# Reordered gathers, scatters and expert stages in a top-k expert kernel

### What does this kernel compute?

```python
scores = (jnp.tanh(xf @ gate_w.T) + 1.0) * 0.5
vals, idx = jax.lax.top_k(scores.T, k)             # k = 512, n = 8 experts
kept_w, flat_idx = vals.T, idx.T.reshape(-1)
y = xf[flat_idx].reshape(k, n, d)
y = _layernorm(y, ln_gamma, ln_beta)
h = jnp.einsum('knd,nfd->knf', y, fc1s) + b1s
h = jax.nn.gelu(h, approximate=True)
o = jnp.einsum('knf,ndf->knd', h, fc2s) + b2s
o = o * kept_w[:, :, None]
out = xf.at[flat_idx].add(o.reshape(k * n, d))     # result: x + out
```

### Which lines change?

GpSimd's list changes from whole experts (four gathers of one, four scatters of another) to gathers in threes and fours between the scatters; the first scatter stands behind 15 gathers where it stood behind 16. On TensorE `fc1`, `fc2` and the next expert's `turn` follow one expert at a time, without the halves of `fc1` of two experts interleaved. The index products of experts 2 and 3 are one group of matmuls, and those of experts 4 to 7 one group, behind expert 0's `fc2`. VectorE's one-hot and index steps move to match; the one-hot buffers hold all eight experts.

```diff
@@ buffers
-        hot_b = sb("hot_b", [P, HOT, BW, B], F16)
-        hot_a = sb("hot_a", [P, HOT, AW, B], F16)
-        hot_id = sb("hot_id", [P, HOT, AW, B], F16)
+        hot_b = sb("hot_b", [P, E, BW, B], F16)
+        hot_a = sb("hot_a", [P, 2, AW, B], F16)
+        hot_id = sb("hot_id", [P, E, AW, B], F16)
@@ -294,11 +295,12 @@
                 pool.tensor_tensor(pg[:, hs, ONE], var[:, hs], half[:, hs], ALU.pow).then_inc(rstd_ready, 1)
             pool.wait_ge(table_out, 16 * NC)
 
-            def gather(e):
-                pool.wait_ge(idx_ready, e + 1)
-                if e >= 3:
-                    pool.wait_ge(gathered[e % 2], ((e - 1) // 2) * (16 * KT))
-                for j in range(KT):
+            def gather(e, tiles):
+                if tiles[0] == 0:
+                    pool.wait_ge(idx_ready, e + 1)
+                    if e >= 3:
+                        pool.wait_ge(gathered[e % 2], ((e - 1) // 2) * (16 * KT))
+                for j in tiles:
                     pool.indirect_dma_start(zg[:, e, j, :], None, table,
                                             bass.IndirectOffsetOnAxis(ap=idx[:, e, j:j + 1], axis=0)
                                             ).then_inc(gathered[e % 2] if e else gathered_0[j // 2], 16)
@@ -314,13 +316,24 @@
                     pool.indirect_dma_start(out, bass.IndirectOffsetOnAxis(ap=idx[:, e, j:j + 1], axis=0),
                                             o[:, e, j, :], None, compute_op=ALU.add).then_inc(scattered, 16)
 
-            ahead = 4
-            for e in range(ahead):
-                gather(e)
-            for e in range(E):
+            for e in range(3):
+                gather(e, range(KT))
+            gather(3, range(0, 3))
+            scatter(0)
+            gather(3, range(3, 4))
+            gather(4, range(0, 3))
+            scatter(1)
+            gather(4, range(3, 4))
+            gather(5, range(0, 2))
+            scatter(2)
+            gather(5, range(2, 4))
+            gather(6, range(0, 1))
+            scatter(3)
+            gather(6, range(1, 4))
+            scatter(4)
+            gather(7, range(KT))
+            for e in range(5, E):
                 scatter(e)
-                if e + ahead < E:
-                    gather(e + ahead)
 
         @blk.scalar
         def _(act):
@@ -543,18 +556,21 @@
             slots(slice(0, 1))
             dve.wait_ge(iota_ready, 3)
 
+            def hot_digits(e):
+
+                dve.tensor_tensor(hot_a[:, e % 2], slot_a[:, e, None, :].to_broadcast([P, AW, B]), iota_a[:],
+                                  ALU.is_equal).then_inc(hot_dv, 1)
+                dve.tensor_tensor(hot_b[:, e], slot_b[:, e, None, :].to_broadcast([P, BW, B]), iota_b[:],
+                                  ALU.is_equal).then_inc(hot_ready, 1)
+
+            def hot_tokens(e):
+                dve.wait_ge(hot_dv, e + 1)
+                dve.tensor_tensor(hot_id[:, e], hot_a[:, e % 2], token[:, None, :].to_broadcast([P, AW, B]),
+                                  ALU.mult).then_inc(hot_ready, 1)
+
             def one_hots(e):
-
-                u = e % HOT
-                if e >= HOT:
-                    dve.wait_ge(idx_mm, e - HOT + 1)
-                dve.tensor_tensor(hot_a[:, u], slot_a[:, e, None, :].to_broadcast([P, AW, B]), iota_a[:],
-                                  ALU.is_equal).then_inc(hot_dv, 1)
-                dve.tensor_tensor(hot_b[:, u], slot_b[:, e, None, :].to_broadcast([P, BW, B]), iota_b[:],
-                                  ALU.is_equal).then_inc(hot_ready, 1)
-                dve.wait_ge(hot_dv, e + 1)
-                dve.tensor_tensor(hot_id[:, u], hot_a[:, u], token[:, None, :].to_broadcast([P, AW, B]),
-                                  ALU.mult).then_inc(hot_ready, 1)
+                hot_digits(e)
+                hot_tokens(e)
 
             def indices(e, at=0):
 
@@ -600,49 +616,41 @@
 
             one_hots(0)
             slots(slice(1, E))
+            hot_digits(1)
             indices(0)
-            one_hots(1)
+            hot_tokens(1)
             one_hots(2)
+            one_hots(3)
             indices(1)
-            one_hots(3)
+            one_hots(4)
+            norm(0, 0, first[0])
             indices(2)
-            norm(0, 0, first[0])
             affine(0, 0, first[0])
-            indices(3)
+            indices(3, AW)
             norm(0, 0, first[1])
             affine(0, 0, first[1])
-            one_hots(4)
             one_hots(5)
+            one_hots(6)
+            one_hots(7)
             norm(1, 1)
-            indices(4)
-            affine(1, 1)
             dve.wait_ge(b2_in, 16)
             finish(0, 0)
-            norm(2, 0)
-            indices(5)
+            affine(1, 1)
             finish(0, 1)
-            affine(2, 0)
-            one_hots(6)
-            one_hots(7)
-            norm(3, 1)
-            finish(1, 0)
-            indices(6)
-            finish(1, 1)
-            affine(3, 1)
-            indices(7, AW)
+            for e in range(BATCH, E):
+                indices(e, (e - BATCH) * AW)
 
             def expert(e, u):
-                norm(e + 2, u)
+                norm(e + 1, 1 - u)
                 finish(e, 0)
+                affine(e + 1, 1 - u)
                 finish(e, 1)
-                affine(e + 2, u)
-
-            with dve.Fori(1, E // 2 - 1, 1) as i:
-                for u in range(2):
-                    expert(i * 2 + u, u)
-            for e in (E - 2, E - 1):
-                for h in range(2):
-                    finish(e, h)
+
+            with dve.Fori(0, E // 2 - 1, 1) as i:
+                for u in (1, 0):
+                    expert(i * 2 + 2 - u, u)
+            for h in range(2):
+                finish(E - 1, h)
 
         @blk.tensor
         def _(pe):
@@ -773,13 +781,13 @@
 
 
                 if e >= HOT:
-                    pe.wait_ge(idx_ready, e + n - HOT)
+                    pe.wait_ge(idx_ready, HOT)
                 pe.wait_ge(hot_ready, 2 * (e + n))
-                u, r = e % HOT, e % HOT * BW
+                r = e % HOT * BW
                 for t in range(B):
                     mm = pe.matmul(ps_idx[r:r + n * BW, 0:n * AW],
-                                   hot_b[:, u:u + n, :, t].rearrange("p e b -> p (e b)"),
-                                   hot_id[:, u:u + n, :, t].rearrange("p e a -> p (e a)"),
+                                   hot_b[:, e:e + n, :, t].rearrange("p e b -> p (e b)"),
+                                   hot_id[:, e:e + n, :, t].rearrange("p e a -> p (e a)"),
                                    start=(t == 0), stop=(t == B - 1))
                 mm.then_inc(idx_mm, n)
 
@@ -822,45 +830,30 @@
             compact(0)
             keep_warm(5, ps_f[FC - 1])
             compact(1)
-            keep_warm(3, ps_f[FC - 1])
-            compact(2)
-            keep_warm(3, ps_f[FC - 1])
-            compact(3)
+            keep_warm(2, ps_f[FC - 1])
+            compact(2, 2)
+            turn(0, 0, first[0])
             keep_warm(1, ps_f[FC - 1])
-            turn(0, 0, first[0])
-            keep_warm(2, ps_f[FC - 1])
             fc1(0, 0, early, first[0])
             turn(0, 0, first[1])
             fc1(0, 0, late, first[0])
             fc1(0, 0, range(FC), first[1])
-            compact(4)
-            compact(5)
             pe.wait_ge(w2_in, 16)
             fc2(0, 0, 0)
             turn(1, 1)
             fc2(0, 0, 1)
-            fc1(1, 1, early)
-            turn(2, 0)
-            fc1(1, 1, late)
-            fc1(2, 0, early)
-            fc2(1, 1, 0)
-            compact(E - 2, 2)
-            fc2(1, 1, 1)
-            turn(3, 1)
-
-            def expert(e, u, more_z=True):
-                fc1(e, u, late)
-                fc1(e + 1, 1 - u, early)
-                for h in range(2):
-                    fc2(e, u, h)
-                if more_z:
-                    turn(e + 2, u)
-
-            with pe.Fori(1, E // 2 - 1, 1) as i:
-                for u in range(2):
-                    expert(i * 2 + u, u)
-            expert(E - 2, 0, more_z=False)
-            fc1(E - 1, 1, late)
+            compact(BATCH, BATCH)
+
+            def expert(e, u):
+                fc1(e, u, range(FC))
+                fc2(e, u, 0)
+                turn(e + 1, 1 - u)
+                fc2(e, u, 1)
+
+            with pe.Fori(0, E // 2 - 1, 1) as i:
+                for u in (1, 0):
+                    expert(i * 2 + 2 - u, u)
+            fc1(E - 1, 1, range(FC))
             for h in range(2):
                 fc2(E - 1, 1, h)
 
```

More of the change, by code:

```diff
@@ L41 @@
 HOT = 4
+BATCH = 4
 WARM = 10
```

### What does the profiler show before the change?

One profiled execution on the slowest core, in us unless ns is written; L12 is line 12 of the kernel. 1 busy time (PEld: TensorE's weight loads), 2 busy tenths in 40 slices (PEclk: granted clock), 3 DMA queues, 4 the chain that ended last, 5 costly groups with the idle time before them and its releaser, 6 DMA issues.

```text
span 182.1 us, 2734 instructions
## 1 busy us (share of the span) xinstructions
PE 129.4 (71%) x845; PEld 88.0 (48%) x845; DVE 85.4 (47%) x327; ACT 51.8 (28%) x137; POOL 100.6 (55%) x86
## 2 busy tenths in 40 slices
PE   7996999222258879999999999999199299700000
PEld 2242677111123547689849958658048247700000
DVE  1677366877777884381694264170240433300000
ACT  3022577388880000050071050533023061100000
POOL 4000257633024057776087787787787766666660
PEclk9999999965556965588799789999969999965555
DMA  3999974524702802224034254345335241424240
GB/s 102 382 309 312 444 260 130 151 81 116 132 4 87 161 17 66 57 51 122 1 41 74 62 69 67 104 39 109 44 30 117 32 41 20 39 18 37 20 35 8
DMA packets 21340, 18.19 MB, mean 100 GB/s; under 512 B 1745, under 2 KB 18513, under 8 KB 21201
## 3 DMA queue, kind: packets, MB, share of 16 engines
q1 hardware_dynamic: 15360, 13.57, 24.9%
q0 software_dynamic: 5632, 4.36, 18.9%
q10 hardware_dynamic: 336, 0.12, 0.2%
HBM read 11.59 MB, written 6.46 MB: 99 GB/s over the span
## 4 chain that ended last, share of the span: by engine, by line
PE 33%; POOL 31%; issue 18%; DVE 8%; ACT 2%; DMA 2%; ACTq 1%; POOLq 1%; DVEq 0%
POOL out L314 23%; POOL zg L302 7%; PE pair L780 6%; PE quad L653 3%; PE bank L653 3%; PE quad L803 3%; PE quad L661 2%; PE pair L725 2%; DMA out<-xTs,idx 2%; PE bank L816 2%; ACT junk L370 2%; PE quad L725 2%; PE bank L711 1%; PE bank L713 1%; PE pair L750 1%
## 5 line engine op out<-in xcount | busy, mean ns | idle before, releaser
L314 POOL DMA_INDIRECT out<-xTs,idx x32 | 50.9, 1589 | 19.9 <-issue 8.5
L384 ACT ACTIVATE hT<-quad,pf 128x512 f32<-128x512 f32 x32 | 21.7, 688 | 79.2 <-PE quad L803 79.2
L302 POOL DMA_INDIRECT zg<-gather_table,idx x32 | 31.2, 976 | 17.7 <-issue 9.4
L803 PE MATMUL quad<-yT,w1t 128*128 128x512 f32 (+1 forms) x72 | 33.4, 605 | 0.6 <-DVE yT L585 0.4
L816 PEld LDWEIGHTS bank<-w2t,hT 128*128 128x128 f32 x256 | 31.8, 202 | 3.4 <-issue 3.4
L816 PE MATMUL bank<-w2t,hT 128*128 128x128 f32 (+1 forms) x256 | 32.4, 286 | 0.0
L282 POOL TENSOR_TENSOR res<-xa,pg 128x512 f32<-128x512 f32 x8 | 9.4, 1183 | 22.8 <-DVE pg L479 22.8
L803 PEld LDWEIGHTS quad<-yT,w1t 128*128 128x128 f32 x72 | 14.5, 217 | 13.7 <-issue 12.0
L577 DVE TENSOR_SCALAR zn<-zg 128x128 f32<-128x128 f32 (+1 forms) x32 | 9.9, 378 | 21.1 <-DMA zg<-gather_table,idx 21.0
L780 PEld LDWEIGHTS pair<-hot_id,hot_b 128*32 128x32 f16 (+1 forms) x224 | 14.7, 157 | 4.8 <-DVE hot_id L556 2.7
L780 PE MATMUL pair<-hot_id,hot_b 128*32 128x16 f16 (+1 forms) x224 | 15.3, 218 | 1.7 <-DVE hot_id L556 1.7
(11 more groups left out here) (135 smaller groups left out, 166.0 us busy)
## 6 DMA issues: line engine op xcount, KB each, us to landing
gather_table<-pg SPq DMA_DIRECT2D x4, 552.0 KB, 6.2
xTs<-in_xT SPq DMA_DIRECT2D x8, 256.0 KB, 5.3
xa<-in_x SPq DMA_DIRECT2D x4, 512.0 KB, 7.9
w1t<-in_fc1T SPq DMA_DIRECT2D x8, 256.0 KB, 3.0
w2t<-in_fc2T SPq DMA_DIRECT2D x1, 2048.0 KB, 10.9
out<-res SPq DMA_DIRECT2D x4, 512.0 KB, 3.3
b2t<-in_b2s SPq DMA_DIRECT2D x1, 512.0 KB, 11.4
zg<-gather_table,idx POOLq DMA_INDIRECT x32, 2.6
```

The costliest lines, as they stand in the source:

```text
L302: pool.indirect_dma_start(zg[:, e, j, :], None, table, bass.IndirectOffsetOnAxis(ap=idx[:, e, j:j + 1], axis=0)).then_inc(gathered[e % 2] ...
L314: pool.indirect_dma_start(out, bass.IndirectOffsetOnAxis(ap=idx[:, e, j:j + 1], axis=0), o[:, e, j, :], None, compute_op=ALU.add).then_inc ...
L384: act.activation(hT[:, u, c, :], ps_f[c], ACT.Gelu_apprx_tanh, bias=pf[:, bass.ds(e * FC + (B1S_ + c), 1)]).then_inc(gelu_ready, 1)
L803: mm = pe.matmul(ps_f[c][:, cs], w1t[:, u, c * P:(c + 1) * P], yT[:, u, cs], start=True, stop=True)
```

### How long did it take before?

| | before |
|---|---|
| median of 3 runs (lowest, highest) | 184.94 us (183.22, 185.11) |
| time of the profiled execution, its span | 183.88 us, 182.1 us |
| TensorE matmul busy (PE) | 129.4 us, 71% |
| GpSimd busy (POOL) | 100.6 us, 55% |
| VectorE busy (DVE) | 85.4 us, 47% |
| ScalarE busy (ACT) | 51.8 us, 28% |
| 32 gathers, line 302, on GpSimd | 31.2 us, 976 ns each |
| 32 scatters, line 314, on GpSimd | 50.9 us, 1589 ns each |
| chain that ended last, by engine | PE 33%, POOL 31%, issue 18%, DVE 8% |

### Did it help?

Change in run time: -3.1%.

The kernel takes 178.39 us (median of 4 runs, 177.31 to 179.4) beside 184.08 us of the kernel before: a ratio of 0.9693, with a 95% interval of 0.9644 to 0.9742, or 5.7 us less. The profiled execution took 177.31 us with a span of 175.5 us (182.1 before).

A forecast was written before the change was run, and what follows sets the result against it. GpSimd's list of gathers and scatters was taken to set the time from about 65 us on; its terms, -5.9 + 1.3 - 1.7 + 2.3 = -4.0 us, gave 180.9 us, with a range of 177.5 to 183.6.

The forecast's parts named there:

- GpSimd sets the time: From about 65 us to the end, GpSimd's one list of 32 gathers and 32 scatters bounds the kernel.
- The first scatter comes 5.9 us earlier, at 84.8 us: GpSimd's first gap: the first scatter follows the fifteenth gather at about 84.8 us instead of 90.67, saving 5.9 us.
- The two reasons given: Expert 0's product was late: TensorE did 64 index products (3.61 us) first, and VectorE did expert 1's affine step first.
- The 0.4 us allowed for later index sums: Ahead of the first scatter: 0.4 us for the first index sums, which now stand behind two one-hot products.
- Plus 1.3 us for the gather that moves behind: On GpSimd the sixteenth gather comes after the first scatter instead of ahead of it: plus 1.3 us.
- Minus 1.7 us for one landing wait filled with gathers: The last four gathers fill one of three waits of about 2.0 us for scatters to land: minus 1.7 us.
- Plus 2.3 us for a new wait ahead of expert 1: Index products of experts 4-7, estimated 7.4 us ahead of expert 1's first layer, make its output some 2.3 us late.
- the sum: The terms along GpSimd, -5.9 + 1.3 - 1.7 + 2.3, gave -4.0 us.
- Later experts keep up: Later experts have 12.6 us of GpSimd time each, more than the estimated 10 us TensorE needs for one alone.
- The way to the other side: TensorE at lower clock needs over 13 us per expert; scatters 1-5 wait 1.2 us each; near 187 us; slower: 0.06.

### Why was the prediction right in its time and off in a term?

The main cause of the gain is that GpSimd, whose list of 32 gathers and 32 scatters sets the end, no longer waits 5.30 us for expert 0's product ahead of its first scatter. TensorE and VectorE now finish expert 0 ahead of the index products of experts 4 and later. The number that shows it: with all of the change but GpSimd's new list the kernel took 179.54 us, against 184.99 us before and 178.39 us with everything; the new list alone took 198.51 us. Putting the index products back ahead of expert 0's second layer, and nothing else, cost 2.85 us (181.24 us), and GpSimd waited 3.36 us ahead of its first scatter again.

- **GpSimd sets the time.** This held. From its first gather on, GpSimd's busy time and waits account for the difference: 5.0 us less waiting for VectorE, 1.9 us less waiting for scatters to land, 1.2 us more in gathers and 0.4 us less in scatters, together 6.1 us of the 6.6 us between the two spans; the other 0.5 us lies ahead of the first gather.
- **The first scatter comes 5.9 us earlier, at 84.8 us.** It came at 84.97 us, 5.7 us earlier, but 0.5 us of that lies ahead of the first gather; from there on it is 5.2 us, as the fifteen gathers in front of it took 1.0 us longer. The two reasons given (products and an affine step ahead of expert 0) are borne out: the kernel before with only these steps and the index sums moved had its first scatter 5.0 us earlier, counted from its first gather. The clock has a part in this that the prediction did not name. With products ahead of it, the first half of expert 0's second layer ran at a mean granted clock of 0.66 of full speed (2.95 us, kernel before) and 0.63 (3.06 us, changed kernel with the products put back), so in part at the lower of the two levels, 0.5; with the products behind it, it ran at 1.00 (2.09 us). So some 0.9 us of the wait was a slower layer and not the products' own time; that their place sets the clock is seen in these traces and not tested by itself. The prediction left out another thing: the changed kernel also starts expert 0's gelu 3.4 us earlier (76.21 against 79.58 us). It moved the product further ahead, to 81.0 us, but GpSimd was still gathering until 84.67 us, so this earned nothing at the first scatter. The 0.4 us allowed for later index sums did not show: the first gather waited for its table.
- **Plus 1.3 us for the gather that moves behind.** It measured 1.25 us.
- **Minus 1.7 us for one landing wait filled with gathers.** It measured 1.9 us. Two such waits remain at the end, where no gathers are left to fill them. The Trainium skill, "DMA: Bandwidth & Descriptors", section "Anatomy of one DMA", puts a fixed cost of about 2.0 us on a DMA issued by GpSimd, most of it until the write is confirmed. The traces before and after are in line with it: GpSimd waits 1.88 to 2.05 us from the end of one expert's last scatter issue to the next expert's first.
- **Plus 2.3 us for a new wait ahead of expert 1. This is the term that failed.** No wait came: expert 1's first product was written 4.3 us ahead of its scatter. The prediction took 7.4 us for the products of four experts, as twice the 3.72 us of two; they took 4.10 us. That is 3.3 us of the 6.6 us between 2.3 us late and 4.3 us early. The rest fits the earlier start of expert 0's layers (3.4 us by its gelu), which the prediction left out; no run tests that by itself. In the group, the mean weight load did not grow with the columns: with 128 columns in 16 bits one took 148 ns, with 64 columns 203 ns. The Trainium skill, "TensorE: Matmul & The Clock Gate", section "Weight-path perf modes", says that a fast weight load is on when a matmul has 128 weight columns and a type other than FP32. The trace is in line with it, as twice the columns took 4.10 us in place of 3.72 us, where going from 32 to 64 columns had taken 3.72 us in place of 1.99 us; that the fast load is the reason is not shown. Without this term the sum is minus 6.3 us, against 5.7 us by the medians, 6.1 us behind the first gather and 6.6 us by the spans. That it comes so close is in part luck, as 1.2 us more in gathers and 0.4 us less in scatters stood in no term. As four singles the products took 6.85 us and expert 1's scatters waited 1.26 us, with part of that in a first layer that ran at a mean granted clock of 0.72 of full speed (5.12 us, against 3.62 us at 1.00).
- **Later experts keep up.** This held, with a wrong number beside it: GpSimd takes 11.4 us, not 12.6 us, for an expert with three gathers between its scatters and the next. TensorE needed 7.8 us for expert 2 at full clock (first layer to first layer, 94.14 to 101.89 us). The way to the other side was a fall to the lower clock with 1.2 us of waiting for each expert. The clock did fall in stretches, but the waits did not come: at 122.42 us, after four microseconds in which TensorE was busy for 0.23 us, half a second layer took 3.57 us at a mean granted clock of 0.53, against 1.95 us at 1.00, and GpSimd did not wait.

What the prediction did not see at all is how far the parts need each other. With the new list and the old order elsewhere, finishing an expert stood on VectorE behind the rows of the expert after next, which the list gathers last, and GpSimd waited 16.3 us in four new places (198.51 us). With VectorE's order turned round the kernel took 189.34 us, still 4.5 us over the one before: expert 6's second layer stood on TensorE behind expert 7's transposes and half of its first layer, expert 7's rows came last, and GpSimd waited 6.21 us. With only the products and VectorE's steps moved in the old program, 4 us of the 5.0 us gained at expert 0 were lost again at expert 1. With the one-expert order on TensorE and VectorE no later product was late, with either list; that this order is what lets gathers be spread as fill is read from these kernels together, as no run changed it alone.

### What carries over to other kernels?

When one engine works through a fixed list and sets the end, look for its first long wait, and move everything that only later entries need behind the work that ends it; once that engine is busy without a gap there, finishing still earlier earns nothing at that entry. Spreading its loads later, as fill for waits, only works when no in-order queue elsewhere puts an early result behind work that needs a late load: check each queue for that before the list is changed. Cost a wider matmul group by a row with its own number of weight columns, not by scaling a narrower one, and look again at when it can start.

### What did the runs show of the hardware?

Groups of TensorE's weight loads by shape, kernel after, 58 to 100 us: count, busy us, mean ns, idle before.

```profile
L788 PEld LDWEIGHTS pair<-hot_id,hot_b 128*128 128x128 f16 x32 | 3.9, 148 | 0.0
L788 PEld LDWEIGHTS pair<-hot_id,hot_b 128*32 128x32 f16 x64 | 3.8, 150 | 2.0 <-DVE hot_id L568 2.0
L788 PEld LDWEIGHTS pair<-hot_id,hot_b 128*64 128x64 f16 x32 | 3.6, 203 | 0.8 <-DVE hot_id L568 0.8
```

With 16-bit weights a group of 32 products took 1.99 us with 32 weight columns, 3.72 us with 64 and 4.10 us with 128: doubling from 64 to 128 columns was nearly free, and the load of 64 columns (203 ns) was slower than that of 128 (148 ns). The means are of loads that overlap (32 loads of 203 ns in 3.6 us busy), so they are not the time between products. The granted clock is not the reason: the group with 64 columns took 3.72 us at 0.50 here and at 1.00 in the kernel before.
